# GpSimd makes the shifts of the first norm and of the far rows at the layer borders, ScalarE scales the far score columns

### What is the reference?

```python
x = layernorm(x)
for l in range(3):
    si, sj = x @ attn_w[l, :d], x @ attn_w[l, d:]          # two score columns of the nodes
    scores = leaky_relu(si[:, :, None] + sj[:, None, :] + attn_b[l], 0.2)
    attn = softmax(where(mask, scores, -inf))
    h = layernorm(x + attn @ x) * g1[l] + beta1[l]          # the first norm
    ff = gelu(h @ W1[l] + b1[l]) @ W2[l] + b2[l]
    x = layernorm(h + ff) * g2[l] + beta2[l]                # the second norm
```

### What was edited?

The two norms' shifts are still the same products. Those of the first norm, and those of the second norm for the far rows at the two layer borders, are now made by GpSimd right behind its power, with a wait on its own result. VectorE's `first_shift` calls and its `second_shift` calls for half B at the borders are gone. The far rows' `s_ij` is now made by ScalarE (`far_scores`), at the head of each step r, ahead of that row's norm; it waits for the power and for a new semaphore `s_mid_ready`. The shifts of half A's second norm, and all of the last layer's second norm, stay on VectorE.

```diff
+            def pool_shift(kind, t):
+                pool.wait_ge(rstd_ready[kind], powers[kind])
+                pool.tensor_scalar(shift[:, kind, t:t + 1], mv[:, kind, t, 0:1], rstd[:, kind, t:t + 1], -1.0, ALU.mult, ALU.mult)\
+                    .then_inc(shift_ready[kind], 1)
+            def first_power(u, r):
+                t = u % HALVES * UR + r
+                power(0, t, t + 1, u * UR + r + 1)
+                pool_shift(0, t)
+            def far_power(u, r):
+                t = UR + r
+                power(1, t, t + 1, u * UR + r + 1)
+                pool_shift(1, t)
...
                 for r in range(UR):
-                    power(0, r, r + 1, A * UR + r + 1)
+                    first_power(A, r)
                 for r in range(UR):
-                    power(0, UR + r, UR + r + 1, B * UR + r + 1)
+                    first_power(B, r)
...
-                        for do, r in ((power, 0), (mask, 0), (power, 1), (affine, 0), (power, 2), (mask, 1), (power, 3), (mask, 2),
-                                      (affine, 1), (affine, 2), (mask, 3), (affine, 3)):
...
+                        for do, r in ((far_power, 0), (mask, 0), (far_power, 1), (affine, 0), (far_power, 2), (mask, 1),
+                                      (far_power, 3), (mask, 2), (affine, 1), (affine, 2), (mask, 3), (affine, 3)):
+                            do(u + 1 if do is mask else u, r)
...
# VectorE
-                    step(dve.scalar_tensor_tensor(s_mid[:, t], neg_sum[:, l + 1], mv[:, 1, t, 0:1], s_raw[:, t], ALU.mult, ALU.add))
+                    ins = dve.scalar_tensor_tensor(s_mid[:, t], neg_sum[:, l + 1], mv[:, 1, t, 0:1], s_raw[:, t], ALU.mult, ALU.add)
+                    if half:
+                        ins.then_inc(s_mid_ready, 1)
+                    else:
+                        step(ins)
...
                 first_sums(A, (2, 3))
-                for r in range(UR):
-                    first_shift(A, r)
...
-                first_shift(B, 0)
-                first_shift(B, 1)
...
-                first_shift(B, 2)
-                first_shift(B, 3)
...
                     second_sum(B, r)
-                    if r and l + 1 < L:
-                        second_shift(B, r - 1)
                     second_stats(B, r)
...
                 if l + 1 < L:
-                    second_shift(B, UR - 1)
                     columns(l + 1, 1)
...
# ScalarE
+            def far_scores(u, r):
+                l, t = u // HALVES, UR + r
+                act.wait_ge(rstd_ready[1], u * UR + r + 1)
+                act.wait_ge(s_mid_ready, l * UR + r + 1)
+                act.activation(s_ij[:, t], s_mid[:, t], ACT.Copy, scale=rstd[:, 1, t:t + 1]).then_inc(s_ready, 1)
...
                     for r in range(UR):
+                        far_scores(B, r)
                         second_norm(B, r)
                         if r < UR - 1:
                             exps(HALVES * (l + 1), r)
```

More of the change, by code:

```diff
@@ L173, in adj_ffn_kernel @@
         s_ready = sem("s_ready")
+        s_mid_ready = sem("s_mid_ready")
         s_done = sem("s_done")
@@ L301, in step @@
                 pool.wait_ge(pool_step, steps[0])
+            powers = [0] * (NORMS + 1)
             def power(kind, a, b, count):
@@ L309, in power @@
                     .then_inc(rstd_ready[kind], 1)
+                powers[kind] += 1
+            def pool_shift(kind, t):
[10 more added lines that the diff above has]
+                pool_shift(1, t)
             def own_edge(it):
@@ L572, in first_sums @@
                     dve.bn_aggr(mv[:, 0, tile[r]], stats[:, 0, tile[r]]).then_inc(var_ready[0], 1)
[L574 to L577, removed]
             def turned_low(u, d):
```

### Where does the old version spend its time?

The page is one execution under the profiler, slowest core; times in us unless marked ns, Lnnn a source line. Parts: engine busy times, 40 slices in busy tenths (PEclk is TensorE's granted clock), DMA queues, the critical chain, the costliest instruction groups (busy, mean ns, idle before and its releaser), DMA issues. The chain is left out here.

```text
span 369.1 us, 5306 instructions; the slowest of 8 cores (361.6 to 369.1 us)
## 1 busy us (share of the span) xinstructions
PE 312.0 (85%) x1776; PEld 217.7 (59%) x1776; DVE 280.2 (76%) x766; ACT 215.1 (58%) x346; POOL 198.6 (54%) x299
## 2 busy tenths in 40 slices
PE   0255699989989688999979968899897899999996
PEld 0244588637648576764844857676383486354485
DVE  2888598897989988978697998896755957945521
ACT  1295559678475337679555533768834854854742
POOL 1370777288605756749860575677998744700000
PEclk9976699999999889999998988999999999999999
DMA  7899700221110000012311000300150000000101
GB/s 135 265 274 245 245 0 2 77 98 56 57 58 2 0 0 3 0 59 63 110 58 58 2 0 0 115 2 0 59 170 2 1 2 1 1 2 0 57 2 57
DMA packets 12843, 21.54 MB, mean 58 GB/s; under 512 B 1424, under 2 KB 9744, under 8 KB 12688
## 3 DMA queue, kind: packets, MB, share of 16 engines
q1 hardware_dynamic: 12816, 21.21, 19.4%
HBM read 20.15 MB, written 1.05 MB: 57 GB/s over the span
## 5 line engine op out<-in xcount | busy, mean ns | idle before, releaser
L1187 PE MATMUL agg<-X,prob 128*128 128x257 f32 x288 | 75.8, 419 | 4.0 <-ACT prob L937 3.8
L1187 PEld LDWEIGHTS agg<-X,prob 128*128 128x128 f32 x288 | 59.0, 212 | 16.6 <-ACT prob L937 7.5
L1251 PE MATMUL ff<-w2s,prob 128*128 128x256 f16 x576 | 65.0, 273 | 0.6 <-DVE prob L587 0.6
L1251 PEld LDWEIGHTS ff<-w2s,prob 128*128 128x128 f16 x576 | 56.0, 98 | 8.6 <-DVE prob L587 1.5
L324 POOL TENSOR_TENSOR prob<-prob,nbr_t 128x512 f32<-128x512 f32 x40 | 49.3, 1254 | 18.2 <-DVE prob L532 18.2
L1227 PE MATMUL work<-inT,w1s 128*128 128x512 f16 x192 | 47.6, 388 | 10.0 <-DVE prob L587 8.1
L937 ACT ACTIVATE prob<-prob,s 128x512 f32<-128x512 f32 x48 | 33.6, 716 | 30.7 <-POOL prob L324 28.2
L892 ACT ACTIVATE h<-h,shift,rstd 128x256 f32<-128x256 f32 x48 | 27.5, 595 | 40.6 <-DVE shift L456 40.4
L307 POOL TENSOR_TENSOR var_e<-mv,eps_row 128x1 f32<-128x1 f32 (+1 forms) x66 | 16.6, 251 | 57.6 <-DVE mv L572 21.1
L1227 PE MATMUL agg<-inT,w1s 128*128 128x512 f16 x192 | 44.5, 381 | 1.0 <-DVE prob L587 1.0
L308 POOL TENSOR_TENSOR rstd<-var_e,neg_half 128x1 f32<-128x1 f32 (+1 forms) x66 | 38.3, 580 | 5.2
(11 more groups left out here) (138 smaller groups left out, 561.7 us busy)
## 6 DMA issues: line engine op xcount, KB each, us to landing
chunk<-in_w SPq DMA_DIRECT2D x20, 512.0 KB, 3.7
prob<-in_adj SPq DMA_DIRECT2D x8, 512.0 KB, 11.4
row_s<-in_rows SPq DMA_DIRECT2D x1, 1536.0 KB, 21.3
X<-in_x SPq DMA_DIRECT2D x2, 512.0 KB, 7.7
nbr<-in_x SPq DMA_DIRECT2D x1, 1024.0 KB, 5.2
attn_row<-in_attn_rows SPq DMA_DIRECT2D x1, 512.0 KB, 5.5
out<-nbr_t SPq DMA_DIRECT2D x2, 256.0 KB, 2.2
out<-nbr_t SPq DMA_DIRECT2D x4, 128.0 KB, 1.9
```

The costliest lines, as they stand in the source:

```text
L1187: ins = pe.matmul(sum_bank[half][r][:, 0:D + 1], prob[:, 1 - half, t, r * P:(r + 1) * P], X[:, t, :], start=(t == 0 or bool(near) and t == ...
L1251: ins = pe.matmul(ff[r % 2][:, 0:D], hid[:, k, i, r * P:(r + 1) * P], w2s[:, slot, j, k], start=(k == 0 and i + j == 0), stop=(k == KH - 1 ...
```

### How fast was the old version?

| what | value |
|---|---|
| time, median of 3 runs | 370.74 us (369.66 to 381.04) |
| the profiled execution | 370.89 us |
| its span, slowest core (core 3) | 369.1 us |
| spans of the 8 cores | 361.6 to 369.1 us |
| TensorE busy | 312.0 us (85%) |
| VectorE busy | 280.2 us (76%) |
| ScalarE busy | 215.1 us (58%) |
| GpSimd busy | 198.6 us (54%) |
| mean granted clock of TensorE, core 3 | 0.953 |

### Did it help?

Run time went up by 0.61%.

| | before | changed |
|---|---|---|
| time, median | 370.39 us (13 runs) | 372.88 us (13 runs) |
| ratio to before, 95% interval | | 1.0061 [1.0041, 1.0080] |
| profiled execution | 370.89 us | 371.78 us |
| span, slowest core | 369.1 us | 370.0 us |
| VectorE busy | 280.2 us | 273.8 us |

The change makes the kernel 0.6% slower, about 2.3 us. Ratios compare undisturbed executions only, each kernel with the kernel before measured beside it; one experiment had too few of them for a ratio and was measured a second time.

The account below looks back on a forecast made before the run. No engine was taken as full where the change acts: VectorE waits for GpSimd's power, TensorE now and then for VectorE. First norm -1.8 us and borders +0.8 us made about -1.0 of 370.7: 369.7 us, range 366.8 to 372.6.

Parts of the forecast that it names:

- The border costs 0.7 us each, partly won back, +0.8 us in all: Both layer borders: TensorE's transpose and aggregations start about 0.7 us later, twice +1.4 us, partly won back, counted as +0.8 us.
- GpSimd's mask of tile 2 comes 1.4 us sooner: Layer borders: VectorE's far part runs sooner, GpSimd paces it, and near tile 2's mask comes about 1.4 us sooner.
- VectorE, running ahead, wins part of it back at the row maxima: Layer borders: VectorE, ahead for the row maxima, wins back part of the +1.4 us, leaving +0.8 us.
- The first norm gives 0.8 us a layer, nothing in the last: First norm: TensorE gains 0.8 us a layer, less what GpSimd adds; nothing or a little in the last layer.
- -1.8 us: First norm, sum over the layers: the kernel gets about 1.8 us faster from its shifts moving to GpSimd.
- A GpSimd shift costs 0.25 us and matters little: First norm: a one-column GpSimd operation takes about 0.25 us with its wait; a half's last norm comes some 0.3 us later.
- nothing or a little: First norm in the last layer: the gain counted there, because GpSimd itself is late.
- The way to the other side: GpSimd not ahead at borders, last column 2 us later at both, added shifts delay the last layer: about 374 us.

### Why was the prediction wrong?

The prediction was 369.7 us, 1.0 us faster, within 366.8 to 372.6; measured were 372.88 us and a ratio of 1.0061, 2.3 us slower. The main cause: at each layer border the last far score column, which releases TensorE's transpose and VectorE's row maxima, stood behind the exponential of near tile 2 in ScalarE's order. That exponential (near tile 2, the third tile of the next layer's near half) waits for GpSimd's mask of the tile. With that one column issued ahead of the exponential, and nothing else changed, the kernel took 370.44 us, ratio 0.9981 [0.9958, 1.0004]: by the ratios 3.0 us less than the changed kernel (2.4 us by the medians), which is the whole loss.

1. *The border costs 0.7 us each, partly won back, +0.8 us in all.* The mechanism was named in the prediction, down to the exponential of tile 2. The size was wrong. With the border part alone (the first norm's shifts back on VectorE) the kernel was 0.86% (3.2 us) slower, ratio 1.0086 [1.0044, 1.0127], and the two borders took 2.07 and 1.94 us more. This is the step that turned the sign.

2. *GpSimd's mask of tile 2 comes 1.4 us sooner.* This is the term of that step that failed; the prediction gave no row for it. Measured from the start of TensorE's last 63 products in front of the border of layer 0 to 1, the mask starts at 12.53 us in the kernel before (126.69 - 114.16) and at 12.08 us in the changed one (124.38 - 112.30): 0.45 us sooner. In the kernel before GpSimd had idle gaps of 0.93, 0.46 and 0.93 us there, waiting for VectorE's variances. In the changed kernel only one gap, 0.46 us, is left; the rest went into the four shifts and into work that lasts longer beside VectorE (the mask of tile 1 takes 1.33 us instead of 1.15, the first affine 0.97 instead of 0.72). So the column came 1.5 us later than before, where 0.7 was forecast: it ran 12.37 us behind those products before and 13.89 us in the changed kernel.

3. *VectorE, running ahead, wins part of it back at the row maxima.* It can't: the same last column also releases VectorE's column products. It was idle 2.54 us for it, where it had made that column itself before. VectorE's lead ended at the engine that now made its input.

4. *The first norm gives 0.8 us a layer, nothing in the last.* VectorE's waits for the power fell as forecast, from 19.3 to 7.9 us, but its waits for ScalarE's turned and hidden tiles grew from 9.7 to 24.3 us, and its idle time in all rose from 88.9 to 96.2 us: ahead of its inputs, it had nothing to work on. In layer 0 the stretch with the first norm became 2.84 us shorter, more than forecast; in layer 1 0.06 us; in layer 2 1.03 us. The stretches behind were 0.93, 1.28 and 1.94 us longer, though. With the first norm's part alone the kernel measured 370.93 us, ratio 0.9992 [0.9959, 1.0024], where -1.8 us was forecast. That sum was too high by its own terms, too: two layers at 0.8 us are 1.6 us, and what GpSimd adds was to come off them.

5. *A GpSimd shift costs 0.25 us and matters little.* From the start of a power to GpSimd's next operation it is 0.52 us without the shift and 0.87 us with it (0.35 us). Behind the first norm GpSimd works without a gap up to the second norm's first power, and the far half's four shifts stand in that run. In layer 1 the power comes 1.0 to 1.2 us later than before, one shift alone having lasted 1.09 us beside VectorE's weight split. In the last layer, where the prediction counted "nothing or a little", this held: the power comes 0.15 us later than before, and what the first norm wins (1.03 us) ends in VectorE's wait for it. With GpSimd's eight products with g1 left out of each layer, the kernel before fell to 362.71 us, ratio 0.9769: that run bounds layers 1 and 2. In the same light setting the first norm's part took 2.06 us off by the medians of four executions each (not clear of the noise), where its stretches show 0.7 us with the full work.

6. *The way to the other side.* The prediction's strongest counter-case was that GpSimd does not pull ahead at the borders and the last column comes 2 us later, which would make 374 us. This is nearly what happened: GpSimd was ahead by 0.45 us, the column came 1.5 us later, and the kernel lost 2.3 of the 3.3 us.

What is shown and what stays open of the first norm. The 0.9 us that layer 0 gives back is not GpSimd's run, as 0.69 us of it stay with GpSimd's products left out. It shows in VectorE's small products behind the near half's row maxima: after a gap of 0.23 us its second product starts behind GpSimd's first product there and lasts 0.63 us instead of 0.15 us, and TensorE waits 0.40 us for what follows, on all eight cores. Why that gap is there stays open. In layer 2 TensorE's clock can be told apart core by core, as below: at the same clock the stretch behind the norm is 1.1 to 1.2 us longer, about the 1.03 us won in front of it, and the rest of the +1.94 us is that more cores had the lower clock. In layer 1 the cores do not fall on clean levels, and how much of the +1.28 us is the clock was not separated.

### What carries over to other kernels?

Work moved to an engine that has time is placed in that engine's order: ask what the new neighbour in front of it waits for, and put the item whose result releases others first. Here 0.28 us of work at each of two borders, on an engine 58% busy, cost 3 us by its place. Before counting an engine's waits as time to be won, look at what it will wait for next: here they moved to the next engine. And an engine that is idle half of the time has no room where its work without gaps sets the next meeting point. Look for the longest unbroken run between two norms, and take work out of it before adding any.

### What did the runs show of the hardware?

A one-column operation on GpSimd that waits for its own engine's result added 0.35 us to the run, of which 0.26 us is busy. Beside a VectorE operation over 128x1024 with two tensor inputs the same operation lasted 1.09 us (157.91 to 159.00, the split ran 157.68 to 158.87). It goes the other way too: VectorE's product over 128x4 lasted 0.63 us beside a GpSimd product over 128x256, and 0.15 us ahead of it.

After TensorE had been idle for 2.9 us in layer 2, some cores got a lower clock and others of the same run did not. The first six products behind that wait in the changed kernel, core 4 and then core 1:

```profile
287.34 2.07 PE L1242 MATMUL work<-inT,w1s 128*128 128x512 f16 x6 [2.94 <-DVE prob L599]
```

```profile
284.95 1.47 PE L1242 MATMUL work<-inT,w1s 128*128 128x512 f16 x6 [2.96 <-DVE prob L599]
```

Four microseconds, from 0.34 us ahead of these products, for each of the two (us, busy time and count of TensorE, weight loads, VectorE, ScalarE, GpSimd, then granted clock, DMA share, GB/s):

```profile
287.00:291.00 4.00, 3.66 (x11) 1.20 (x12) 3.86 (x10) 2.56 (x5) 3.54 (x9) 0.63 0.00 0
```

```profile
284.61:288.61 4.00, 3.20 (x14) 1.30 (x15) 3.86 (x10) 2.80 (x6) 3.55 (x9) 1.00 0.00 0
```

The mean of 0.63 is a stretch in part at 1.2 and in part at 2.4 GHz. It costs 0.8 us: the stretch to the attention product takes 24.6 us on six cores and 25.4 us on two in the kernel before, and 25.75 us on three cores and 26.5 us on five in the changed kernel. With GpSimd's products left out, where the long wait is gone, all eight cores agree within 0.02 us (20.90 to 20.92). A kernel that waits at such a place scatters by itself, so a difference of less than a microsecond between two traces has to be read on all cores.
